# Sums over edges: the decays spread over the channels by TensorE from three bf16 pieces instead of by DMA, and the attention weights loaded in two parts

### What does this kernel compute?

```python
scores = jnp.sum(Q * K, axis=-1) / math.sqrt(HD)
m = jax.ops.segment_max(scores, src, num_segments=num_nodes)
ex = jnp.exp(scores - m[src])
denom = jax.ops.segment_sum(ex, src, num_segments=num_nodes)
attn = ex / denom[src]
wv = attn[:, :, None] * V
out = jax.ops.segment_sum(wv, src, num_segments=num_nodes)
out = out.reshape(num_nodes, D)
out = out @ Wo_w + Wo_b
h = _layernorm(h_n + out, ln1_g, ln1_b)
ff = jax.nn.gelu(h @ ffn1_w + ffn1_b, approximate=False) @ ffn2_w + ffn2_b
h = _layernorm(h + ff, ln2_g, ln2_b)
```

### Which lines change?

Each decay is split into three bf16 pieces that add up to it (`fade_1`, `fade_2`, `fade_3`), by two copies on ScalarE and two subtractions on VectorE. The pieces go to DRAM as 12 rows (4 heads by 3 pieces) and come back as one tile of 12 partitions for all edges, in two loads. For each group and each half of the channels one bf16 matmul with a 12 x 128 matrix of zeros and ones (`spread`, built by GpSimd) adds the three pieces and writes them to the 64 partitions of each head, in PSUM; ScalarE copies that to SBUF, where the scan reads it. The four DMAs of each group are gone. The load of the shares is split: those of the first four groups are fetched as soon as the shares are stored, the others after the first load of the decays.

```diff
 BIG = 1.5e38
+PIECES = 3
+EARLY = 4
 J = 4
...
     share_rows = nc.dram_tensor("share_rows", (E_PAD, HEADS), F32).ap()
-    fade_rows = nc.dram_tensor("fade_rows", (HEADS, E_PAD), F32).ap()
+    fade_rows = nc.dram_tensor("fade_rows", (HEADS, PIECES, E_PAD), BF16).ap()
     attn_rows = nc.dram_tensor("attn_rows", (E_PAD, D), F32).ap()
...
         a_all = sb("a_all", [P, T, HEADS])
-        fade_b = sb("fade_b", [P, 3, KD, GE])
+        fade_1 = sb("fade_1", [P, HEADS, T], BF16)
+        fade_2 = sb("fade_2", [P, HEADS, T], BF16)
+        fade_3 = sb("fade_3", [P, HEADS, T], BF16)
+        left = sb("left", [P, HEADS, T])
+        fade_all = sb("fade_all", [HEADS * PIECES, E_PAD], BF16)
+        ones_b = sb("ones_b", [HEADS * PIECES, KD, 2, HD], BF16)
+        spread = sb("spread", [HEADS * PIECES, KD, 2, HD], BF16)
+        fade_sb = sb("fade_sb", [P, 2, KD, GE])
         wv = sb("wv", [P, 2, J, D])
...
         y = sb("y", [P, 2, J, D])
-        p_lane = pb("p_lane")
+        p_fd = [pb(f"p_fd{m}") for m in range(KD)]
+        p_lane = p_fd[0]
         p_w = [[pb(f"p_w{u}{m}") for m in range(KD)] for u in range(2)]
...
         t_out = sem("t_out")
-        t_share = sem("t_share")
+        t_share = [sem(f"t_share{i}") for i in range(2)]
+        t_fade = [sem(f"t_fade{i}") for i in range(2)]
+        t_spread = sem("t_spread")
         g_v = [sem(f"g_v{i}") for i in range(3)]
-        g_f = [sem(f"g_f{i}") for i in range(3)]
+        g_f = sem("g_f")
+        g_fs = sem("g_fs")
         g_wv = sem("g_wv")
...
         AHEAD = 3
-        ENDS_M, LANE_M, LANE_F, FALLS, ENDS_D, LANE_D, DONE_SHARE, DONE_FADE = 8, 10, 12, 17, 19, 20, 25, 26
+        ENDS_M, LANE_M, LANE_F, FALLS, ENDS_D, LANE_D, DONE_DEN = 8, 10, 12, 17, 19, 20, 21
+        DONE_SHARE, FADE, LEFT, DONE_FADE = 25, 26, 27, 28
 
...
 
-            def load_fade(g):
-                c, n = g % AHEAD, columns_of(g) * P
-                if g >= AHEAD:
-                    sp.wait_ge(g_num, KD * (g - AHEAD) + KD)
-                for h in range(HEADS):
-                    half = h % 2 * HD
-                    sp.dma_start(fade_b[half:half + HD, c, h // 2, 0:n],
-                                 fade_rows[h, g * GE:g * GE + n].partition_broadcast(HD)).then_inc(g_f[c], 16)
-
             sp.wait_ge(t_zero, 1)
...
                 load_v(g)
+            early = EARLY * GE
             sp.wait_ge(t_v, DONE_SHARE)
             sp.dma_start(share_rows.rearrange("(p t) h -> p t h", t=T), share[:]).then_inc(t_out, 16)
+            sp.wait_ge(t_out, 16)
+            sp.dma_start(a_all[:, 0:EARLY * J, :],
+                         share_rows[0:early, :].rearrange("(t p) h -> p t h", p=P)).then_inc(t_share[0], 16)
+            sp.wait_ge(t_a, 5)
             sp.wait_ge(t_v, DONE_FADE)
-            sp.dma_start(fade_rows.rearrange("h (p t) -> p h t", t=T), fade[:]).then_inc(t_out, 16)
-            sp.wait_ge(t_out, 32)
-            sp.dma_start(a_all[:], share_rows.rearrange("(t p) h -> p t h", p=P)).then_inc(t_share, 16)
-            for g in range(AHEAD):
-                load_fade(g)
+            for c, tile in enumerate((fade_1, fade_2, fade_3)):
+                sp.dma_start(fade_rows[:, c, :].rearrange("h (p t) -> p h t", t=T), tile[:]).then_inc(t_out, 16)
+            sp.wait_ge(t_out, 64)
+            sp.dma_start(fade_all[:, 0:early],
+                         fade_rows[:, :, 0:early].rearrange("h c n -> (h c) n")).then_inc(t_fade[0], 16)
+            sp.dma_start(a_all[:, EARLY * J:T, :],
+                         share_rows[early:E_PAD, :].rearrange("(t p) h -> p t h", p=P)).then_inc(t_share[1], 16)
+            sp.dma_start(fade_all[:, early:E_PAD],
+                         fade_rows[:, :, early:E_PAD].rearrange("h c n -> (h c) n")).then_inc(t_fade[1], 16)
             for g in range(NGE):
...
                     load_v(g + AHEAD - 1)
-                    load_fade(g + AHEAD - 1)
                 u, n = g % 2, columns_of(g)
...
             pool.memset(lane_d[:], 0.0).then_inc(t_zero, 1)
+            pool.memset(ones_b[:], 1.0).then_inc(t_spread, 1)
+            pool.wait_ge(t_spread, 1)
+            pool.affine_select(out=spread[:], in_=ones_b[:], compare_op=ALU.is_ge, fill=0.0, base=0,
+                               pattern=[[-2 * PIECES, KD], [-PIECES, 2], [0, HD]],
+                               channel_multiplier=1).then_inc(t_spread, 1)
+            pool.wait_ge(t_spread, 2)
+            pool.affine_select(out=spread[:], in_=spread[:], compare_op=ALU.is_ge, fill=0.0, base=PIECES - 1,
+                               pattern=[[2 * PIECES, KD], [PIECES, 2], [0, HD]],
+                               channel_multiplier=-1).then_inc(t_spread, 1)
             for g in range(NGE):
...
                 pool.wait_ge(g_v[c], 16 * (g // AHEAD + 1))
-                if g == 0:
-                    pool.wait_ge(t_share, 16)
+                if g in (0, EARLY):
+                    pool.wait_ge(t_share[min(g, 1)], 16)
                 if g >= 2:
...
 
+            def fades(g):
+
+                n = columns_of(g) * P
+                if g in (0, EARLY):
+                    pe.wait_ge(t_fade[min(g, 1)], 16)
+                for m in range(KD):
+                    if g >= 1:
+                        pe.wait_ge(g_fs, KD * (g - 1) + m + 1)
+                    pe.matmul(p_fd[m][:, 0:n], spread[:, m, :, :].rearrange("p a d -> p (a d)"),
+                              fade_all[:, g * GE:g * GE + n], start=True, stop=True).then_inc(g_f, 1)
+
             def project(g):
...
             turn(0)
+            pe.wait_ge(t_v, DONE_DEN)
+            pe.wait_ge(t_spread, 3)
+            fades(0)
             for g in range(NGE):
...
                     turn(g + 1)
+                    fades(g + 1)
                 project(g)
...
             act.activation(prob[:], rise[:], ACT.Exp).then_inc(t_a, 1)
+            act.wait_ge(t_v, FADE)
+            act.activation(fade_1[:], fade[:], ACT.Copy).then_inc(t_a, 1)
+            act.wait_ge(t_v, LEFT)
+            act.activation(fade_2[:], left[:], ACT.Copy).then_inc(t_a, 1)
+            for g in range(NGE):
+                u, n = g % 2, columns_of(g) * P
+                for m in range(KD):
+                    act.wait_ge(g_f, KD * g + m + 1)
+                    if g >= 2:
+                        act.wait_ge(g_num, KD * (g - 2) + m + 1)
+                    act.activation(fade_sb[:, u, m, 0:n], p_fd[m][:, 0:n], ACT.Copy).then_inc(g_fs, 1)
 
...
             dve.tensor_tensor(fade[:], fade[:], over[:], ALU.mult).then_inc(t_v, 1)
+            dve.wait_ge(t_a, 4)
+            dve.tensor_tensor(left[:], fade[:], fade_1[:], ALU.subtract).then_inc(t_v, 1)
+            dve.wait_ge(t_a, 5)
+            dve.wait_ge(t_v, LEFT)
+            dve.tensor_tensor(fade_3[:], left[:], fade_2[:], ALU.subtract).then_inc(t_v, 1)
 
             def sums(g, m):
-                c, u, n = g % AHEAD, g % 2, columns_of(g) * P
-                dve.wait_ge(g_f[c], 16 * HEADS * (g // AHEAD + 1))
+                u, n = g % 2, columns_of(g) * P
+                dve.wait_ge(g_fs, KD * g + m + 1)
                 dve.wait_ge(g_t, KD * g + m + 1)
...
                     dve.wait_ge(g_o, y_count(g - 2))
-                dve.tensor_tensor_scan(num[:, u, m, 0:n], fade_b[:, c, m, 0:n], p_w[u][m][:, 0:n],
+                dve.tensor_tensor_scan(num[:, u, m, 0:n], fade_sb[:, u, m, 0:n], p_w[u][m][:, 0:n],
                                        num[:, 1 - u, m, GE - 1:GE] if g else 0.0, ALU.mult, ALU.add).then_inc(g_num, 1)
```

### Where does the old version spend its time?

The page is one execution under the profiler, slowest core; times in us unless marked ns, Lnnn a source line. Parts: engine busy times, 40 slices in busy tenths (PEclk is TensorE's granted clock), DMA queues, the critical chain, the costliest instruction groups (busy, mean ns, idle before and its releaser), DMA issues. The chain is left out here.

```text
span 3298.3 us, 54278 instructions
## 1 busy us (share of the span) xinstructions
PE 3126.8 (95%) x15325; PEld 2555.0 (77%) x15325; DVE 2567.0 (78%) x6656; ACT 1780.4 (54%) x3028; POOL 1626.3 (49%) x1128
## 2 busy tenths in 40 slices
PE   6999999757599999999999999999999999999997
PEld 3888888645488888888888888888888888888886
DVE  8666665444478888888888888888888888888887
ACT  1332222100156666666666666666666666666665
POOL 4554544222355555555555555555555555555551
PEclk8999999878799999999999999999999999999998
DMA  3433333257311111111111111111111111111111
GB/s 101 127 111 110 111 107 108 57 152 218 110 31 44 45 54 44 55 43 44 55 44 54 44 43 55 44 49 49 44 55 43 45 53 44 55 43 44 54 44 41
DMA packets 161321, 220.75 MB, mean 67 GB/s; under 512 B 64897, under 2 KB 114115, under 8 KB 161233
## 3 DMA queue, kind: packets, MB, share of 16 engines
q1 hardware_dynamic: 128304, 169.30, 17.4%
q0 software_dynamic: 32928, 50.34, 5.0%
HBM read 181.43 MB, written 77.82 MB: 79 GB/s over the span
## 5 line engine op out<-in xcount | busy, mean ns | idle before, releaser
L1334 DVE TENSOR_TENSOR a_lo<-a,a_hi 128x512 fp32r<-128x512 f32 (+1 forms) x784 | 759.9, 970 | 284.7 <-ACT a_hi L1292 280.8
L1286 ACT ACTIVATE a<-p_a,b_c 128x512 f32<-128x512 f32 (+1 forms) x784 | 539.0, 687 | 678.9 <-PE p_a L1203 618.9
L1157 POOL DMA_INDIRECT z<-attn_rows,slot x392 | 474.4, 1210 | 455.9 <-ACT z L1275 348.2
L1216 PE MATMUL p_f<-a_hi,w_hi 128*128 128x512 f32 x1568 | 633.7, 404 | 0.2 <-DVE t_sb L1345 0.2
L1198 PE MATMUL p_a<-h_hi,w_hi 128*128 128x512 f32 x1568 | 630.7, 402 | 1.6 <-ACT h_hi L1321 1.6
L1199 PE MATMUL p_a<-h_hi,w_lo 128*128 128x512 f32 x1568 | 621.4, 396 | 0.0
L1218 PE MATMUL p_f<-a_hi,w_lo 128*128 128x512 f32 x1568 | 620.9, 396 | 0.0
L1292 ACT ACTIVATE a_hi<-a 128x512 fp32r<-128x512 f32 (+1 forms) x784 | 494.8, 631 | 72.2 <-ACT a L1286 0.7
L1203 PE MATMUL p_a<-h_lo,w_hi 128*128 128x512 f32 x1568 | 493.6, 396 | 0.0
L1222 PE MATMUL p_f<-a_lo,w_hi 128*128 128x512 f32 x1568 | 492.7, 395 | 0.0
L1167 POOL TENSOR_TENSOR x<-xt,be_r 128x1024 f32<-128x1024 f32 x98 | 236.0, 2409 | 453.0 <-DVE r L1449 453.0
(11 more groups left out here) (178 smaller groups left out, 5181.6 us busy)
## 6 DMA issues: line engine op xcount, KB each, us to landing
xt<-in_x_dram SPq DMA_DIRECT2D x97, 512.0 KB, 4.1
out_dram<-o SPq DMA_DIRECT2D x97, 512.0 KB, 4.8
got<-in_edge_attr_dram SPq DMA_DIRECT2D x24, 512.0 KB, 3.9
vt<-edge_rows SPq DMA_DIRECT2D x24, 512.0 KB, 5.6
fade_b<-fade_rows SPq DMA_DIRECT2D x96, 128.0 KB, 4.3
attn_rows<-y SPq DMA_DIRECT2D x24, 512.0 KB, 3.7
z<-attn_rows,slot POOLq DMA_INDIRECT x392, 2.6
key_bc<-key_row SPq DMA_DIRECT2D x24, 256.0 KB, 4.0
```

Of the source, the lines that this page charges most:

```text
L1157: pool.indirect_dma_start(z[0:q, u, j, :], None, attn_rows, bass.IndirectOffsetOnAxis(ap=slot[0:q, u, j:j + 1], axis=0), bounds_check=E_PA ...
L1216: pe.matmul(p_f[m][:, 0:n], w2_hi[:, f, m * P:(m + 1) * P], a_hi[:, s, 0:n], start=(f == 0), stop=False)
L1286: act.activation(a32[:, s, 0:n], p_a[f % 2][:, 0:n], ACT.Gelu, bias=b1_c[:, f:f + 1]).then_inc(n_a32, 1)
L1334: dve.tensor_tensor(a_lo[:, s, 0:n], a32[:, s, 0:n], a_hi[:, s, 0:n].bitcast(F32), ALU.subtract).then_inc(n_alo, 1)
```

### How fast was the old version?

| what | value |
|---|---|
| median of three timed runs | 3301.99 us (3301.61 to 3303.94) |
| the profiled execution: its own time / its span | 3299.99 / 3298.3 us |
| granted TensorE clock over the span | 0.972 of full speed |
| busy over the span: PE, DVE, ACT, POOL | 95%, 78%, 54%, 49% |
| edge sums, 700 to 720 us: PE, DVE, ACT, POOL busy of 20 us | 15.41, 10.10, 0.00, 6.47 us |
| the same 20 us: granted clock, DMA busy share | 0.83, 0.75 |
| transposes of group 3 begin, of group 23 begin (20 groups later) | 701.13, 851.27 us |
| first instruction of the node stage | 866.35 us |
| DMA from issue to landing, median: `vt` 512 KB, one `fade_b` 128 KB | 5.6, 4.3 us |
| the same: `attn_rows` store 512 KB, node stage's `xt` load 512 KB | 3.7, 4.1 us |
| all decays to DRAM, all shares from DRAM, issue to landing | 3.2, 9.3 us |

### Faster or slower?

Run time went up by 0.68%.

The changed kernel takes 3323.49 us (median of four runs, 3323.40 to 3325.08) against 3302.40 us before (median of four, 3301.61 to 3303.94): a ratio of 1.0068, 95% interval 1.0055 to 1.0081. It is 21 us slower; 25 us faster had been forecast.

What follows compares the result with a forecast made beforehand. A ring through SyncE's program and the load of `vt` was taken to bound the groups; 3302 us less 20 for the groups and 5 for the start gave 3277 us, 3264 to 3291 us 8 times in 10.

Steps and rivals of the forecast that it cites:

- A ring through the load of the values sets the time of a group: Edge sums: no engine is full; GpSimd waits for `vt`, and a ring through SyncE's program takes 14.5 us for two groups.
- From the load's issue to GpSimd's start, 6.6 us would fall to 4.5 us: Edge sums, load of `vt`: without four 128 KB transfers a group in its queue, issue to start falls to about 4.5 us.
- The sum: Edge sums: ring 13.0 us for two groups, 6.5 a group against 7.5; about 20 us over 20 groups, 3277 us in all.
- The two matmuls would lengthen the first leg, from the transposes to the next load's issue, by 0.5 us: Edge sums, TensorE: two added bf16 matmuls between transposes and projection lengthen the ring's first part by an estimated 0.5 us.
- The start of the stage would give 5 us: Before the first scan: early shares of four groups leave the decays to set the time, about 11 us against 16.4.
- The node stage should not move: Node stage, after the edge sums: its time was to stay the same, with no term in the sum.
- The strongest way to the other side: Edge sums: `vt` lands no sooner, matmul and copy add 0.5 us for 25 groups; about 3314 us; slower given 0.02.

### Why was the prediction wrong?

The change makes the kernel 21 us slower (3302.4 to 3323.5) for two reasons.

**The main cause: the two spreading matmuls stand between the transposes and the projection, where TensorE runs at half clock after each wait for the values.** In most pairs of groups they also keep it there longer. With two such matmuls added to the kernel before, on constant data and read by nobody, the kernel went from 3296.5 to 3324.0 us. With the changed kernel's matmuls moved ahead of the transposes, nothing else touched, the time per group fell from 8.21 to 7.04 us, and the kernel stood 1.3 us above its own kernel before in place of 21.1. Their own work is 0.60 us at full clock.

**The second cause, 7.8 us: ScalarE's program became longer ahead of the node stage.** With 52 idle copies added on ScalarE to the kernel before, the untouched node stage went from 2431.9 to 2441.1 us; with 30 copies more in the changed kernel it went from 2439.7 back to 2432.0.

Against them stands a gain of 8 us (3296.45 to 3288.54), measured with the four DMAs gone and the spreading left out after group 1.

Step by step:

- *A ring through the load of the values sets the time of a group: right.* In the odd groups no step of it has slack, before and after: TensorE's transposes begin 1.95 to 1.96 us after GpSimd starts its product, which takes 1.90 us itself. Two groups took 15.01 us before, 16.42 after, 14.07 with the matmuls ahead of the transposes, 16.97 with matmuls added to the kernel before.
- *From the load's issue to GpSimd's start, 6.6 us would fall to 4.5 us: nearly right for the group it was read from, and worth next to nothing.* Groups run in pairs, and there are two rings, one through the even and one through the odd groups. The forecast had read an even group; in the means of those 6.54 us fell to 4.76 us. The longer ring was the odd one, 15.01 against 14.21 us, and there the same leg was 5.31 us and fell to 5.15. This is the step that failed on the side of the gain: one ring's saving was booked on the other. With the four DMAs gone and no matmul in their place, the whole kernel gained 8 us, and over half of that at the start of the stage. The sum had a slip besides: its ring went from 14.5 to 13.0 us for two groups, which is 15 us over 20 groups; the 20 us came from setting 6.5 us against the measured 7.5, though half of 14.5 is 7.25. That the legs read fell 0.5 us short of two measured groups was a sign that another ring was longer.
- *The two matmuls would lengthen the first leg, from the transposes to the next load's issue, by 0.5 us: wrong by a factor of three. This is the step that failed on the side of the loss.* In the odd groups it grew from 7.75 to 9.32 us: 0.9 us up to the start of the projection, 0.7 us in the projection itself. 0.5 us is about their price at full clock. After a wait of 3 us they take 1.03 us, the first weight load of the projection stands idle for 0.84 us behind them, and the granted clock stays at 0.50 for longer: in one pair of the kernel before it was back at 1.00 by 750.0 us, 4.3 us after the transposes began; in one pair after, TensorE was busy without a gap from 749.0 to 755.5 us, all of it at half clock. With the spreading over 128 rows, 116 of them zero, the clock came back within 3.5 us in half of the pairs and the time per group fell to 7.50 us; that form also left less idle time ahead of the projection's weight loads, so that which of the two does it stays open. The Trainium skill, "TensorE: Matmul & The Clock Gate", section "HAM oscillation — how this bites in real kernels", tells of a loop that waits for a DMA in each tile and so starts each tile cold. The trace agrees: in each pair of groups from 700 to 840 us the clock fell to 0.50 about the end of the wait for the values. The granted clock of 0.83 had stood in the table ahead of the forecast and went into no term of it.
- *The start of the stage would give 5 us: it gave 3.6 us at the first scan (686.36 to 682.80), 1.3 us at group 3.* From the issue of the first store of the decays to the issue of the load behind it took 6.9 us (672.58 to 679.46), where 4.5 had been estimated, and the first projection then ran at half clock, 6.4 us against 3.7.
- *The node stage should not move: wrong, +7.8 us.* Its code is unchanged, but its loop has two ways to run. In the slower one a pair of groups takes 48.84 us and not 48.63. In all four traces with the slower one, a Gelu of ScalarE starts 0.29 us late, once, near the start of the loop, and nothing on the other engines is late in the 60 us before it; in the four others it is on time. No run moved this start alone. A slip of that size does not always tip the loop: with the spreading left out after group 1, single pairs took 48.83 us and the next ones 48.63 again.
- *The strongest way to the other side was named as matmul and copy in the chain of each group, 3314 us, and slower was given a chance of 0.02.* The place of the matmuls was right and the size was not: it counted full-clock durations. The copy cost next to nothing: with the matmuls moved ahead and every copy still there, the kernel stood 1.3 us above its own kernel before.

### What carries over to other kernels?

Price a matmul by the clock of the place where it will stand. In a loop like this one, where TensorE waits once in each turn, the work right behind the wait ran at half clock, and what was put there cost double and more; the same matmuls ahead of the transposes cost nothing that these runs can tell. Where two groups share a ring, add up the legs of each parity before a gain is booked. And when a stage is slower whose code did not change, look for the first instruction that is late against the other trace: here a slower loop began at a start that was 0.29 us late, and 30 idle copies on ScalarE took both away.

### What did the runs show of the hardware?

- A bf16 matmul of 12 rows is not cheap for what follows. Behind it the next 128-row weight load stood idle for 0.84 us at half clock; behind one of 128 rows with the same columns, for 0.27 us. At full clock it was 0.42 us behind 12 rows.
- How many instructions ScalarE has ahead of a loop moved a start inside it by 0.29 us: late with 769 recorded instructions ahead (four kernels), on time with 671, 677 and 799. The Trainium skill, "Runtime: NRT & Kernel Launch", section "Instruction fetch mechanics", says that an engine streams its program in blocks and that a taken branch can force a fetch. The late start stands in a loop that branches back; that it is a fetch, no run here shows.
- That one late start was never made good. The first two of GpSimd's eight gathers in a pair of groups took 1.0 instead of 1.5 us, and VectorE's four products in one of the two groups 1.50 instead of 1.38 us, until the loop's end; and each of the eight profiled kernels had one of two node stages, 2432 us or 2440 to 2441 us, never one between. The Trainium skill, "SBUF — State Buffer", section "SBUF: two separate sides", says that VectorE and GpSimd share one port pair, and that in some of VectorE's modes the one that starts first holds it for a whole instruction. The durations would fit that; that these instructions met on the port, no run here shows.
